# First attention of a fused block: transposing and projecting the probabilities one slot later, returned rows added on GpSimd, all evictions of prepared tiles on ScalarE

**Profile.** The page is one execution under the profiler, slowest core; times in us unless marked ns, Lnnn a source line. Parts: engine busy times, 40 slices in busy tenths (PEclk is TensorE's granted clock), DMA queues, the critical chain, the costliest instruction groups (busy, mean ns, idle before and its releaser), DMA issues. The chain is left out here.

```text
span 1980.8 us, 35193 instructions
## 1 busy us (share of the span) xinstructions
PE 1495.5 (76%) x11884; PEld 1184.0 (60%) x11885; DVE 1139.8 (58%) x2699; ACT 757.8 (38%) x1346; POOL 982.6 (50%) x922
## 2 busy tenths in 40 slices
PE   6858885878877998988988977218777777777763
PEld 4647883555555776766756754117667666666662
DVE  6545553898765477767877786403233444454445
ACT  3323332444433554645646544203333333333331
POOL 4654555656641114564464546535555455555553
PEclk9889887989898998999999998659988889888886
DMA  9955343689740001111111116374345566676645
GB/s 299 287 165 149 120 144 110 179 228 314 207 119 23 1 2 47 52 66 49 49 65 47 63 49 254 124 213 142 122 126 162 189 199 201 200 217 197 188 141 173
DMA packets 193523, 281.23 MB, mean 142 GB/s; under 512 B 28515, under 2 KB 160240, under 8 KB 190582
## 3 DMA queue, kind: packets, MB, share of 16 engines
q1 hardware_dynamic: 145446, 155.12, 27.6%
q0 software_dynamic: 34560, 84.30, 12.0%
q10 hardware_dynamic: 13392, 40.11, 6.1%
HBM read 137.66 MB, written 152.25 MB: 146 GB/s over the span
## 5 line engine op out<-in xcount | busy, mean ns | idle before, releaser
L2395 POOL DMA_INDIRECT y_rows<-se_ys,se_yidx x320 | 324.4, 1014 | 326.0 <-issue 291.3
L1555 POOL DMA_INDIRECT x_slots<-wide,a_sidx x256 | 257.3, 1005 | 94.7 <-issue 70.8
L2424 PE MATMUL ps<-wide,se_hT 128*128 x640 | 190.4, 450 | 115.3 <-ACT se_hT L2475 114.4
L2424 PEld LDWEIGHTS ps<-wide,se_hT 128*128 128x128 f32 x640 | 138.4, 228 | 141.0 <-issue 120.4
L1542 POOL TENSOR_TENSOR flat<-flat,a_rs 128x512 f32<-128x512 f32 x64 | 70.0, 1094 | 285.1 <-DVE a_rs L2039 283.2
L2541 DVE SCALAR_TENSOR_TENSOR se_h<-ps,se_h 128x512 f32<-128x512 f32 x80 | 55.3, 692 | 203.4 <-ACT se_h L2479 177.4
L2455 PE MATMUL ps<-w_up,se_xsT 128*128 x1280 | 166.7, 286 | 5.2 <-issue 4.2
L2455 PEld LDWEIGHTS ps<-w_up,se_xsT 128*128 128x128 f32 x1280 | 156.9, 200 | 12.3 <-issue 12.0
L1665 PE MATMUL ps<-w_up 128*128 128x256 f32 x448 | 118.4, 415 | 29.5 <-issue 19.2
L2436 PE MATMUL ps<-ident,se_xs 128*128 128x128 f32 x640 | 93.7, 295 | 60.8 <-DMA se_xs<-x_slots 59.8
L2472 ACT COPY se_xsT<-ps 128x512 f32<-128x512 f32 x80 | 46.9, 587 | 236.5 <-PE ps L2436 113.4
(11 more groups left out here) (373 smaller groups left out, 3643.0 us busy)
## 6 DMA issues: line engine op xcount, KB each, us to landing
x_slots<-wide SPq DMA_DIRECT2D x50, 1032.0 KB, 13.6
se_xs<-x_slots SPq DMA_DIRECT2D x80, 516.0 KB
se_got<-y_rows ACTq DMA_DIRECT2D x56, 512.0 KB
wide<-x_slots SPq DMA_DIRECT2D x20, 516.0 KB
e_xr<-in_x SPq DMA_DIRECT2D x16, 512.0 KB
w_up<-in_up SPq DMA_DIRECT2D x8, 1024.0 KB
wide<-in_down SPq DMA_DIRECT2D x5, 1024.0 KB
y_rows<-se_ys,se_yidx POOLq DMA_INDIRECT x320
```

The lines of the kernel that those rows point to most:

```text
L1555: pool.indirect_dma_start(out=x_slots, out_offset=bass.IndirectOffsetOnAxis(ap=sidx[:, r % 2, t, k_:k_ + 1], axis=0), in_=stage[:, t, k_, ...
L2395: pool.indirect_dma_start(out=y_rows, out_offset=bass.IndirectOffsetOnAxis(ap=yidx[:, (w - 2) % TR, b:b + 1], axis=0), in_=ys[:, (w - 2) % ...
L2424: last = pe.matmul(y_bank(w, side)[:, (b % 2) * D:(b % 2 + 1) * D], hT[:, b, :], w_dn[:, bass.ds(e[b], 1), :].rearrange("p o n -> p (o n)" ...
```

**Timings so far.**

| what | value |
|---|---|
| median of three runs | 1971.9 us (1968.36 to 1982.61) |
| the profiled execution | 1982.52 us, its span 1980.8 us |
| busy over the span | PE 1495.5, PEld 1184.0, DVE 1139.8, ACT 757.8, POOL 982.6 us |
| first attention, first scores to the last mean and variance | 329.87 to about 610.8 us of the span |
| mean granted TensorE clock | 0.886 of full |

**Reference program.**

```python
h = _L0_cond_ref(x, ...)                       # first experts: two returned rows and a shared part per row
q, k, v = (einsum('bsd,ed->bse', h, W).reshape(b, s, H, DK).transpose(0, 2, 1, 3) for W in (Wq, Wk, Wv))
scores = einsum('bhqd,bhkd->bhqk', q, k) / sqrt(DK) + bias
attn = softmax(scores, axis=-1)
out = einsum('bhqk,bhkd->bhqd', attn, v).transpose(0, 2, 1, 3).reshape(b, s, d)
x = x + einsum('bsd,ed->bse', out, Wo)
```

**Modification.** It makes four moves. The pipeline gets one slot longer: `transpose_p`, `transposed_p`, `outputs` and `output` work on tile n-3 instead of n-2, `project` and `projected` on n-4 instead of n-3; the slots run to NT+4. `add_rows` goes from DVE to POOL, with two tiles in one instruction (128x512), twice each in slots 3, 4, 7, 8, 11, 12, 15, 16, ahead of that slot's shift; SP's waits for free buffers follow it. All items, of this attention and of the next, are evicted by ACT; item 7 after the transposed copy. On DVE `projected` stands ahead of the row sums. The once-only steps move a slot on, and `normalized` is split over slots 26 and 27.

```diff
+            NORMALIZED_AT = {6: (0, 1), 7: (2, 3)}
             def slots(body):
-                for n in range(NT + 3):
+                for n in range(NT + 4):
...
-            RETURNED_FROM = 2
+            RETURNED_AT = {4 * (i // 2) + 3 + i % 2: i for i in range(NT // 4)}
...
-                            sp.wait_ge(added1, 4 + 2 * max(0, 4 * b + 2 * w - 2))
+                            sp.wait_ge(added1, 4 + 2 * max(0, 2 * b + w - 1))
...
+                def add_rows(i):
+                    a_ = acc[:, NT // 2 + 2 * i:NT // 2 + 2 * i + 2, :]
+                    pool.wait_ge(got1_in[i % 2], (2 * K1 + 1 + i // 2) * 16)
+                    pool.tensor_tensor(a_, a_, got[:, i % 2, :, 0, :], ALU.add).then_inc(added1, 1)
+                    pool.wait_ge(added1, 4 + 2 * i + 1)
+                    pool.tensor_tensor(a_, a_, got[:, i % 2, :, 1, :], ALU.add).then_inc(added1, 1)
                 def slot(n, items):
                     b, t = n // TPB, n % TPB
+                    if n in RETURNED_AT:
+                        add_rows(RETURNED_AT[n])
                     if t in (1, 2) and b + 1 < NB:
                         keys_apart(pool, b + 1, t - 1)
...
-                            pe.wait_ge(added1, b + 1 if b < 4 else 4 + 2 * (b - 3) * TPB)
+                            pe.wait_ge(added1, 4 + 2 * (b - 3) * K1)
...
-                    if live(n - 2):
-                        transpose_p(n - 2)
                     if live(n - 3):
-                        project(n - 3)
+                        transpose_p(n - 3)
+                    if live(n - 4):
+                        project(n - 4)
                     for k in items[1:]:
                         item(k)
-                    if live(n - 2):
-                        outputs(n - 2)
+                    if live(n - 3):
+                        outputs(n - 3)
...
-                    if i == 0:
-                        act.copy(hT[:, 0, :], item_bank(k)).then_inc(item_out, 1)
+                    if i < 2:
+                        act.copy(hT[:, i, :], item_bank(k)).then_inc(item_out, 1)
...
                         wait(act, o_ps, (b - 1) * TPB)
-                        for dst, src in value_parts(b, 0):
+                        for dst, src in value_parts(b, i - 6):
                             last = act.copy(dst, src)
...
                 item(6)
+                item(7)
                 def slot(n, items):
+                    early = [k for k in items[:1] if k % ITEMS != 7]
-                    if n == KNOWN + 3:
+                    if n == KNOWN + 4:
                         act.wait_ge(dev_eps, 1)
                         act.activation(dev[:, 0:KNOWN], dev[:, 0:KNOWN], ACT.Sqrt).then_inc(dev_rooted, 1)
...
                     if live(n - 1):
                         exponential(n - 1)
-                    for k in items[:1]:
+                    for k in early:
                         item(k)
-                    if live(n - 2):
-                        transposed_p(n - 2)
-                    for k in items[1:]:
+                    if live(n - 3):
+                        transposed_p(n - 3)
+                    for k in items[len(early):]:
                         item(k)
-                    if live(n - 2):
-                        output(n - 2)
+                    if live(n - 3):
+                        output(n - 3)
...
-                    if n == KNOWN + 5:
-                        later.normalized(dve, 0)
-                    if 0 <= n - RETURNED_FROM < NT // 2:
-                        add_rows(n - RETURNED_FROM)
+                    if n - KNOWN in NORMALIZED_AT:
+                        later.normalized(dve, 0, NORMALIZED_AT[n - KNOWN])
                     if live(n):
                         if n == 0:
                             dve.wait_ge(bias1_in, 32)
                         add_bias(n)
                         maxima(n)
+                    if live(n - 4):
+                        projected(n - 4)
                     if live(n - 1):
                         row_sums(n - 1)
-                    for k in items:
-                        item(k)
-                    if live(n - 3):
-                        projected(n - 3)
...
             def item_act(act, i, src):
-                if i == 0:
-                    return act.activation(xT_[:, 0, :], src, ACT.Copy, scale=gin[:, 0:1])
+                if i < C:
+                    return act.activation(xT_[:, i, :], src, ACT.Copy, scale=gin[:, i:i + 1])
```

More of the change, by code:

```diff
@@ L1150, in item @@
                     if k >= LATER:
[L1151 to L1155 removed]
+                        act.wait_ge(item_ps, k + 1)
+                        later.item_act(act, k - LATER, ps[:, 1, :]).then_inc(item_out, 1)
                         return
                     act.wait_ge(item_ps, k + 1)
[L1158 to L1159 removed]
+                    if i < 2:
+                        act.copy(hT[:, i, :], item_bank(k)).then_inc(item_out, 1)
                     elif i < 4:
@@ L1199, in slot @@
                         exponential(n - 1)
-                    for k in items[:1]:
+                    for k in early:
                         item(k)
-                    if live(n - 2):
-                        transposed_p(n - 2)
-                    for k in items[1:]:
+                    if live(n - 3):
+                        transposed_p(n - 3)
+                    for k in items[len(early):]:
                         item(k)
-                    if live(n - 2):
-                        output(n - 2)
+                    if live(n - 3):
+                        output(n - 3)
                 slots(slot)
             def vector_program(dve):
-                def item(k):
-                    b, i = k // ITEMS, k % ITEMS
-                    if k >= LATER:
-                        if not later.on_act(k - LATER):
-                            dve.wait_ge(item_ps, k + 1)
-                            later.item_dve(dve, k - LATER, ps[:, 1, :]).then_inc(item_out, 1)
-                    elif i == 1:
-                        dve.wait_ge(item_ps, k + 1)
-                        dve.tensor_copy(hT[:, 1, :], item_bank(k)).then_inc(item_out, 1)
-                    elif i == 7:
-                        dve.wait_ge(item_ps, k + 1)
-                        if b == 0:
-                            dve.wait_ge(v_zero, 1)
-                            dve.wait_ge(item_out, k)
-                        wait(dve, o_ps, (b - 1) * TPB)
-                        for dst, src in value_parts(b, 1):
-                            last = dve.tensor_copy(dst, src)
-                        last.then_inc(item_out, 1)
                 def add_bias(n):
@@ L1266, in projected @@
                     dve.wait_ge(tile_done, n + 1)
-                item(7)
                 later.dve_constants(dve)
@@ L1960, in mask_terms, with normalized @@
                                   ).then_inc(madd_ready, 1)
-            def normalized(dve, b):
-                for t in range(TPB):
+            def normalized(dve, b, tiles):
+                for t in tiles:
                     n = b * TPB + t
@@ L1968, in normalized @@
                                              ALU.subtract, ALU.mult)
-                last.then_inc(xb_ready, 1)
+                if t == TPB - 1:
+                    last.then_inc(xb_ready, 1)
             ITEMS = 4 + J2
-            def on_act(i):
-                return i in (0, 2) or i >= 4 and i % 2 == 0
             def item_pe(pe, i, out):
@@ L2015, in item_dve @@
                         for h in range(2):
-                            last = dve.tensor_copy(
+                            last = act.copy(
                                 v[h * S:(h + 1) * S].rearrange("p (t s) d -> p t s d", s=2)[:, :, s, :],
@@ L2019, in item_dve @@
                     return last
-                return dve.tensor_scalar(q[:, i - 4, :], src, DH2 ** -0.5, None, ALU.mult)
+                return act.activation(q[:, i - 4, :], src, ACT.Copy, scale=DH2 ** -0.5)
             def vector_program(dve):
```

24 lines of the change are left out of this document (4 added, 20 removed).

**Outcome.** The edit saved 1.6% of the run time.

The changed kernel takes 1936.9 us (median of four runs, 1935.67 to 1940.32) against 1970.1 for the kernel before beside it (1958.09 to 1982.61): ratio 0.9841, 95% interval 0.9803 to 0.9879. The forecast was 1940, range 1926 to 1961. The profiled execution takes 1940.32 us with a span of 1938.6.

What follows compares the result with a forecast made beforehand. VectorE was taken to set the pace up to slot 16 and PE, interrupted, after it. Terms of -22.9, -6.6, -2.3 and -0.2 make -32.0 us, from the median 1971.9 to 1940, range 1926 to 1961.

Steps and rivals of the forecast that it cites:

- The block: Four slots of the changed pipeline, t=1, 2, 3 and 0: 6.59+6.59+6.6+6.63 = 26.4 us, PE last everywhere.
- Slots 5 to 27: These pipeline slots: 156.3 us against 179.25, -22.9, including +4.5 for the square root's table loads.
- Additions on GpSimd: Row additions moved from VectorE to GpSimd: 1.09 us each, GpSimd's block 23.4 us, less than PE's block.
- Slots 28 to 31: The four slots with the second attention's items: 35.2 us against 41.85, -6.6.
- The start: First slots of the stage: -2.3 us (0.6+0.6+1.1), keeping PE's unexplained stall of 3.67 us in slot 3.
- The drain: End of the stage: one slot more, but the last tile's chain takes 12.4 us instead of 12.59, -0.2.
- The cover of the later slot: Transposes one slot later hide GpSimd's additions; without that cover up to 2 us come back per block.
- The normalizations at slots 26 and 27: Two in place of one, 0.87 us each at the head of VectorE slots with 1.7 us spare: cost nothing.
- C: Rival: GpSimd's additions hold VectorE up as before, slots 5 to 16 stay at 8.05; -14.6, 1957 us; chance 0.08.
- E: Rival: returned rows come late and GpSimd waits ahead of its shift; slower, 1992 us; chance 0.05.
- B: Rival: ScalarE's order becomes the bound, at 0.5 us a slot taking back 16; 1956 us; chance 0.13.
- D: Rival: padding transfers set the pace; blocks at 32 us, only 9.1 of the sum stays; 1963 us; chance 0.08.

Runs made afterwards that it cites:

- e11: Changed kernel with two once-only ScalarE steps moved from t=0 to t=1 and VectorE's reciprocal with them: 1925.2 us, ratio 0.986 to the kernel before.
- e7: Changed kernel with two more 128x512 operations ahead of each pair of GpSimd additions: 1913.5 us, ratio 0.988 to the kernel before.
- e6: Changed kernel with GpSimd's additions covering only 4 of each tile's 256 columns: 1904.8 us, ratio 0.985 to the kernel before.
- e0: Changed kernel run once more, unedited: 1938.7 us, ratio 0.989 to the kernel before, stage 251.3 us.
- e3: Changed kernel without the extra pipeline slot: 1966.7 us, ratio 0.997 to the kernel before, stage 278.0 us.
- e1: Kernel before with only the additions moved to GpSimd: 1966.2 us, ratio 0.995 to the kernel before, stage 278.5 us.
- e10: Kernel before with only the extra pipeline slot added: 1971.6 us, ratio 1.006 to the kernel before, stage 275.2 us.
- e4: Changed kernel with items 1, 7 and the odd later items evicted by VectorE again: 1997.3 us, ratio 1.010 to the kernel before.
- e2: Changed kernel with the 128x512 additions back on VectorE, at the head of its slot: 1945.1 us, ratio 0.985 to the kernel before.
- e5: Changed kernel with `projected` behind the row sums on VectorE again: 1912.7 us, ratio 0.988 to the kernel before.
- e9: e11 with item 7 after the projection on PE and, in three-item slots, the second between transposes and projection: 1930.4 us, ratio 0.986 to the kernel before.

**Why the prediction held, point by point.**

- **The block.** Predicted 6.59 + 6.59 + 6.6 + 6.63 = 26.4; measured 6.58 + 6.59 + 6.67 + 6.63 = 26.47, with and without additions. The wait of 1.0 us that I took from the order of `o_ps` shows as 1.05, released by ScalarE; PE's stop before `outputs` is 0.61 at t=3, nowhere over 0.7. VectorE has 59.90/12 = 5.0 us a slot, under the 5.6.
- **Slots 5 to 27.** Predicted -22.9, measured 179.25 to 158.79, -20.5. The 2.4 missing: the constants that ScalarE prepares for the second attention stand at the head of slot 8, a t=0 like the square root's, and I had overlooked them: 7.98 instead of 6.63 (e11 took 1.34 of it away). The rest is 0.07 a block at t=3, slot 25 (6.93), and slot 24 at 11.52 where 6.63 + 4.5 makes 11.13. That the 4.5 came out near is luck. Item 1's wait is 2.19 us, and PE goes on at a granted clock of 0.53 in the window above; in e7 the same wait was followed by the full clock, and slot 24 took 9.12. So the wait behind the table loads is worth 2.5, and the other 2.4 are the lower clock, which the sum did not have. The changed kernel, then e7:

```profile
500.23 0.91 PE L207 MATMUL ps<-ident,acc 128*128 128x128 f32 x4 [2.19 <-ACT wide L1166]
501.81 3.78 PE L213 MATMUL ps<-wide 128*128 128x512 f32 x4 [0.68 <-ACT wide L1166]
```

```profile
512.56 0.66 PE L207 MATMUL ps<-ident,acc 128*128 128x128 f32 x4 [2.20 <-ACT wide L1169]
513.96 1.99 PE L213 MATMUL ps<-wide 128*128 128x512 f32 x4 [0.74 <-ACT wide L1169]
```

- **Additions on GpSimd.** Predicted 1.09, measured 1.27: the price came from the 128x512 row, whose second input is the small `a_rs`; here both inputs are full. No run tests whether that is the reason. GpSimd's block is 71.40/3 = 23.8 us instead of 23.4. It cost nothing (e6), and twice as many would have (e7). The range 0.407 to 1.720 that the prediction gives for an addition before is that of the first of its two lines; the second reached 2.01, as its row shows. The sum doesn't use it.
- **Slots 28 to 31.** 35.2 predicted, 35.23 measured; -6.6 is exact.
- **The start.** Predicted -2.3, measured -6.4, slots 0 to 4 from 47.28 to 40.90. Slot 3 alone gives 4.3: PE's stop there was 1.91 us instead of 3.67, in `outputs` and not in the scores. That it may lie anywhere in the first slots and takes 0.7 to 6.9 us was beyond one trace; I had kept it with "without it 6.5 more". The other four slots give 2.1.
- **The drain.** Predicted -0.2, measured +0.25 up to the second attention's first matmul.
- **The sum.** -32.0 predicted, -33.2 in the stage, -33.3 between the medians. The mechanism was right, and the terms were mis-sized in opposite directions: the start by -4.1, slots 5 to 27 by +2.4, the drain by +0.45. That they nearly cancel is luck, and so is agreement to 1.2 us in a stage that differs by 4.0 between two executions (e0's stage gives -29.2).
- **The cover of the later slot.** "Up to 2 us come back per block" was too low. Without the slot (e3) the wait is 2.25 us (3.32 in slot 12), near the 2 us followed through GpSimd, but slots 8, 12, 16 and 20 grow by 2.6 to 5.4, because the granted clock falls behind it; slot 24, where it did not fall, takes 9.11.
- **The normalizations at slots 26 and 27.** I had 0.87 us each from the row of before and called them free. They are free, but each pair takes 2.23: one tile lasts 0.32 us, and the other, begun just after GpSimd's normalization, 1.99; before, they took 0.40 to 0.76. In e11, where a pair took 3.81, 0.7 came back.
- **Rivals.** C (additions only change engines) and E (late transfers) are refuted by the rows of the first section and by e6. For B (ScalarE as the bound) there is one regular wait of 1.05 and one of 0.68 a block, both in the sum. D (a pace from elsewhere) is refuted: the transfers' share rose from 0.93 to 1.04 with the pace.

What the experiments add is that the parts are worth little singly. From slot 8 on, the additions alone give 1.7 (e1), the extra slot alone 0.2 (e10), everything but the extra slot 5.1 (e3), and everything but the evictions by ScalarE costs 34 (e4); together they give 23.2. The evictions by ScalarE alone were not run. Only the move of the additions (some 4 of it, e2) and `projected` ahead of the row sums (up to 2, e5) can go without much loss. PE has three deadlines in a slot: the bank that `projected` must free, the evictions of items 1 and 7, and the probabilities that must be there. As long as one of them is missed it stops, and behind its stops it often ran on at the lower clock.

**What to carry to other kernels.**

In a software pipeline with several deadlines per slot, lay out for the bottleneck engine every event that it waits for, and move all late ones at once: an experiment with one of them may show nothing, and then says nothing against the others. Put once-only steps into the slots in which the fewest evictions queue behind them, and look at what the other engines run beside them. When a stage is to be compared to a few microseconds, repeat the same kernel first and compare slot by slot.

**What was not expected of the hardware.**

- **A stop often costs twice.** After stops of PE of 2.19 (changed kernel, slot 24), 2.25 (e3) and 2.85 us (e4), the rows above show the lower of the two clock levels (1.2 instead of 2.4 GHz): L213 at 3.78 us instead of 1.99, a mean granted clock of 0.53 and 0.60 in the windows of 7.3 and 8.5 us from the first two. Shorter stops were followed by it too: 1.08 and 0.72 us in e0, 1.04 in slot 27 of e11. Not always: after 2.20 us in e7 and 2.44 in e4, PE went on at the full level (L213 at 1.99, L207 at 0.66), and the pair of stops of e0 was not followed by the lower clock in the changed kernel's first execution. In e1 `outputs`, after 2.48 us, still ran at 0.65 us, and the transposes 1.9 us later took 1.91 instead of 1.04. What decides it is not shown.
- **VectorE and GpSimd hold each other up in casts and tensor_scalar from SBUF to SBUF.** The normalization on GpSimd went from 1.90 to 2.98 beside a tensor_scalar of 1.21; where GpSimd was first, VectorE's went from 0.22 to 1.95 and from 1.21 to 2.34. The prediction quoted the rule that an instruction with one SBUF input goes free; these instructions each read one large SBUF input (the second kind only with a few values per partition beside it) and don't. The Trainium skill (SBUF — State Buffer, Who interferes with whom) excepts them in the same list: in the modes that use two ports, copies, casts and tensor_scalar can take the pair that is shared with GpSimd, and who issues first keeps it for its whole instruction. These rows agree, in both directions; the prediction left that half of the list out.
- **PE's unexplained stop** in the first slots of the stage: 3.67 us in slot 3 of the kernel before, 1.91 in slot 3 after, 2.05 in slot 5 of e0, 6.86 in e1, 5.35 in e9, each with "issue" as its releaser. The transfers in the traces point to a cause. In all 15 of these stops (13 profiles) PE goes on 1.23 to 1.52 us after a packet of 16 KB has landed on the queue that the pages list as "q8 instruction": in the kernel before it landed at 359.38 and PE went on at 360.75, after the change 357.61 and 359.05, in e1 363.01 and 364.53. In e10, which has no such stop, the first of these packets starts 24.3 us after the first scores, against 28.6 in the kernel before and 30.9 in e1. So PE most likely had run out of instructions. No run moves these packets, and why they come late is open.
